# A language-model block on one core: order of work in the first group, at the scan's entry, and in routing

**Profile.** One profiled execution on the slowest core, in us unless ns is written; L12 is line 12 of the kernel. 1 busy time (PEld: TensorE's weight loads), 2 busy tenths in 40 slices (PEclk: granted clock), 3 DMA queues, 4 the chain that ended last, 5 costly groups with the idle time before them and its releaser, 6 DMA issues.

```text
span 820.8 us, 14841 instructions
## 1 busy us (share of the span) xinstructions
PE 716.8 (87%) x4834; PEld 617.4 (75%) x4835; DVE 532.8 (65%) x881; ACT 549.8 (67%) x833; POOL 486.0 (59%) x308
## 2 busy tenths in 40 slices
PE   2799956898899989998899865799999999999994
PEld 1344425787789878987799754699999999999993
DVE  2776678998999899988999758433333333333331
ACT  1369898999999999999999610444444444444430
POOL 6828405999999999999999800123333333333322
PEclk9899986999999999999999995799999999999998
DMA  5300010111111243114512316066221222222221
GB/s 123 66 2 2 2 41 17 60 54 39 55 51 52 91 160 106 46 62 142 154 49 101 125 52 155 26 187 186 38 33 32 37 38 38 38 32 33 37 32 20
DMA packets 46301, 53.65 MB, mean 65 GB/s; under 512 B 15952, under 2 KB 33808, under 8 KB 46128
## 3 DMA queue, kind: packets, MB, share of 16 engines
q1 hardware_dynamic: 38000, 40.74, 16.4%
q0 software_dynamic: 8256, 12.33, 9.1%
HBM read 43.61 MB, written 9.44 MB: 65 GB/s over the span
## 4 chain that ended last, share of the span: by engine, by line
PE 62%; ACT 21%; DVE 8%; POOL 3%; issue 3%; DMA 2%; POOLq 0%; DVEq 0%; ACTq 0%
PE bank L1341 47%; ACT arena L756 9%; ACT arena L762 9%; PE bank L1435 7%; PE bank L1447 6%; PE bank L1611 1%; DMA h_res<-in_embedding,id_u 1%; DVE arena L963 1%; DVE arena L1067 1%; POOL h_res L453 1%; POOL rows_sb L533 1%; POOL arena L549 1%; PE bank L1456 1%; DMA out<-rows_sb,to_u 0%; PE bank L1359 0%
## 5 line engine op out<-in xcount | busy, mean ns | idle before, releaser
L1067 DVE TENSOR_TENSOR_SCAN arena<-arena,bank 128x512 f32<-128x512 f32 x170 | 199.0, 1206 | 9.6 <-POOL g_own L533 3.2
L1435 PE MATMUL bank<-ident,arena 128*128 128x128 f32 x1024 | 160.3, 281 | 30.0 <-ACT arena L756 21.6
L756 ACT ACTIVATE arena<-arena 128x512 f32<-128x512 f32 x256 | 181.4, 711 | 5.3 <-PE bank L1435 4.5
L762 ACT ACTIVATE arena<-arena 128x508 f32<-128x508 f32 x256 | 180.2, 706 | 2.9 <-DVE arena L1060 2.9
L581 POOL DMA_INDIRECT out<-rows_sb,to_u x39 | 61.9, 1587 | 174.3 <-DVE from_u L1256 81.8
L1435 PEld LDWEIGHTS bank<-ident,arena 128*128 128x128 f32 x1024 | 120.8, 144 | 53.3 <-issue 24.6
L1341 PEld LDWEIGHTS bank<-xT,arena 128*128 128x128 f32 x1248 | 147.6, 194 | 4.8 <-ACT hT L857 1.9
L1341 PE MATMUL bank<-xT,arena 128*128 128x128 f32 x1248 | 148.1, 278 | 2.2 <-ACT xT L844 2.2
L533 POOL TENSOR_TENSOR rows_sb<-hT,c_bc 128x1024 f32<-128x1024 f32 x43 | 102.3, 2378 | 38.0 <-DVE hT L1067 36.1
L1067 DVE TENSOR_TENSOR_SCAN hT<-arena,bank 128x512 f32<-128x512 f32 x86 | 101.3, 1205 | 7.0 <-POOL rows_sb L533 2.3
L533 POOL TENSOR_TENSOR g_own<-arena,c_bc 128x1024 f32<-128x1024 f32 x43 | 102.3, 2379 | 5.3 <-DVE arena L1067 3.7
(11 more groups left out here) (213 smaller groups left out, 1011.9 us busy)
## 6 DMA issues: line engine op xcount, KB each, us to landing
c_bc<-c_rows SPq DMA_DIRECT2D x64, 256.0 KB, 3.2
arena<-in_w SPq DMA_DIRECT2D x16, 1024.0 KB, 6.7
expert_in<-hact SPq DMA_DIRECT2D x4, 512.0 KB, 4.6
out<-h_res SPq DMA_DIRECT2D x4, 512.0 KB, 5.3
arena<-in_w_in SPq DMA_DIRECT2D x1, 1024.0 KB, 5.2
h_res<-in_b SPq DMA_DIRECT2D x1, 1024.0 KB, 9.3
rows_sb<-expert_in,from_u POOLq DMA_INDIRECT x39, 2.8
out<-rows_sb,to_u POOLq DMA_INDIRECT x39, 3.8
```

The costliest lines, as they stand in the source:

```text
L756: nc.scalar.activation(wT[:, q % WSL, j, :], dtuT[:, j, :], ACT.Copy, scale=bT[:, j, q:q + 1]).then_inc(s["wT_ready"], 1)
L762: nc.scalar.activation(seqs(decay[u % ASL])[:, :, 1:L], seqs(dt_sb[:, g, d, :])[:, :, 1:L], ACT.Exp, scale=a_sb[:, d, n:n + 1]).then_inc(s ...
L1067: nc.vector.tensor_tensor_scan(h_buf[u % HSL], decay[u % ASL], dbt_ps[u % DSL][:, :], 0.0, ALU.mult, ALU.add).then_inc(s["scan_ready"], 1)
L1435: ins = nc.tensor.transpose(dbt_ps[u % DSL][:, bass.ts(j, P)], wT[:, q % WSL, j, bass.ts(d, P)], ident[:, :])
```

**Starting point.**

| | before |
|---|---|
| median of 3 runs (lowest to highest) | 822.38 us (821.78 to 823.06) |
| profiled execution, its own time | 822.55 us |
| span in the profile | 820.8 us |
| busy PE / DVE / ACT / POOL | 716.8 / 532.8 / 549.8 / 486.0 us |
| chain that ended last, by engine | PE 62%, ACT 21%, DVE 8%, POOL 3%, issue 3%, DMA 2% |

**Reference program.**

```python
# 16 sequences of 128 tokens, width 256; inner width 512, 16 states, 8 experts, top 2
h = embedding[x]
h = h + mamba(layernorm(h))     # inside: u = layernorm(its input), residual = its input
    # xc, z = split(norm(u) @ W_in.T)
    # xconv = silu(conv_b + sum_k shifted(xc, k) * conv_w[:, k])          4 taps
    # dt, B, C = split(xconv @ W_xproj.T);  dt = softplus(dt @ W_dt.T + b_dt)
    # h_t = exp(dt * A) * h_(t-1) + dt * B * xconv;   y = (h * C).sum + xconv * Dskip
    # out = (y * silu(z)) @ W_out.T + residual
x = layernorm(h)
probs = softmax(x @ router_w.T)                       # 2048 tokens x 8
p, i = top_k(probs, 2);  p = p / (p.sum() + 1e-8)
for e in range(8):
    out += cw[:, e] * (gelu(x @ w1[e].T + b1[e]) @ w2[e].T + b2[e])
h = h + out
```

**Patch.** In the front, VectorE takes the residual of the first group first, then half of the convolution, then the statistics of the second group, then the other half; GpSimd does the first mask before the second gather, and the second group's roots before the fourth gather. At the scan's entry the first columns of four decay buffers are cleared before the last two softplus sums, and ScalarE makes the first four decays once those are cleared, without waiting for the last group's sums; the first group's turned inputs are copied between the last corrections. In routing, the maxima and their indices of the first three groups are taken in the scan, at steps 54 and 56 of the next group. The gates come from the exponentials of the two largest logits rather than from masked sums. Last, TensorE counts the taken rows after the first tile's up product instead of before its rows are turned, in bank 2 instead of bank 7, and VectorE adds the first bias before it uses the count.

```diff
@@ -89,6 +89,7 @@
     X2C_AT = [45, 49]
     LOGIT_AT = [46, 50]
     LOGC_AT = [47, 51]
+    TOP_AT, TOP_INDEX_AT = 54, 56
     DTU_AT = [42, 44, 46, 48]
     DTT_AT = [52, 54, 56, 57]
     DTC_AT = [53, 55, 57, 58]
@@ -283,7 +285,7 @@
             steps_spread b_turned bT_ready dtu_turned dtuT_ready wT_ready dbt_ready
             pool_turns dve_turns act_turns dtu_ready decay_ready scan_ready g_ready
             g_used y_even_out y_odd_out yT_ready skip_set yg_ready mix_ready h2_ready var3_ready rstd3_ready
-            x2_ready x2_stored h2_stored x2_turned x2T_ready logits_ready logits_read shifted
+            x2_ready x2_stored h2_stored x2_turned x2T_ready logits_ready logits_read topped shifted
             expo_ready hot_ready
             ranks_ready order_ready onehots_ready lists_ready warmed bias_in experts_ready from_ready
             xt_turned xT_ready up_ready biased hid_ready w1_moved down_ready
@@ -503,16 +505,16 @@
             gather(0)
             pool.wait_ge(s["ok_ready"], 1)
             roots(0)
+            mask(0)
             gather(1)
-            mask(0)
+            gather(2)
+            roots(1)
             pool.wait_ge(s["weights_in"], 16 * LOADS)
             pool.wait_ge(s["rows_clear"], 2)
             strips = wxp_sb.rearrange("p k (s r) -> p k s r", r=STRIP)
             nc.gpsimd.tensor_copy(strips[:, :, 1:ND, 0:R],
                                   strips[:, :, 0:1, 0:R].broadcast_to([P, ND, ND - 1, R])).then_inc(s["steps_spread"], 1)
-            gather(2)
             gather(3)
-            roots(1)
             mask(1)
             roots(2)
             mask(2)
@@ -758,7 +760,7 @@
 
             def decay_of(u):
                 g, n, d = u // STEP_TILES, u // ND % NS, u % ND
-                act.wait_ge(s["scan_ready"], u - ASL + 1) if u >= ASL else act.wait_ge(s["columns_clear"], ASL)
+                act.wait_ge(s["scan_ready"], u - ASL + 1) if u >= ASL else act.wait_ge(s["columns_clear"], u + 1)
                 nc.scalar.activation(seqs(decay[u % ASL])[:, :, 1:L], seqs(dt_sb[:, g, d, :])[:, :, 1:L],
                                      ACT.Exp, scale=a_sb[:, d, n:n + 1]).then_inc(s["decay_ready"], 1)
 
@@ -787,13 +789,13 @@
             for w in range(W_LEAD // 2):
                 with_b(w)
             act.wait_ge(s["dt_ready"], DT_POOL)
-            act.wait_ge(s["dt2_ready"], DT_DVE)
             for u in range(DECAY_LEAD // 2):
                 decay_of(u)
             for w in range(W_LEAD // 2, W_LEAD):
                 with_b(w)
             for u in range(DECAY_LEAD // 2, DECAY_LEAD):
                 decay_of(u)
+            act.wait_ge(s["dt2_ready"], DT_DVE)
             for g in range(NG):
                 for v in range(STEP_TILES):
                     u = g * STEP_TILES + v
@@ -838,6 +840,8 @@
 
             act.wait_ge(s["shifted"], 1)
             nc.scalar.activation(ex, ex, ACT.Exp).then_inc(s["expo_ready"], 1)
+            act.wait_ge(s["shifted"], 2)
+            nc.scalar.activation(ex2, ex2, ACT.Exp).then_inc(s["expo_ready"], 1)
 
             def xT_copy(i):
                 act.wait_ge(s["xt_turned"], i + 1)
@@ -953,23 +957,26 @@
                         op0=ALU.mult, op1=ALU.add))
                 chain.settle()
 
+            def conv_pair(g, pair):
+                for back in range(1, TAPS):
+                    for d in (2 * pair, 2 * pair + 1):
+                        if back == 1:
+                            dve.wait_ge(s["conv_started"], g * ND + d + 1)
+                        x, acc = seqs(x_ps[d][:, :]), seqs(conv_acc[:, d, :])
+                        ins = nc.vector.scalar_tensor_tensor(
+                            out=acc[:, :, back:L], in0=x[:, :, 0:L - back],
+                            scalar=convw_sb[:, d, TAPS - 1 - back:TAPS - back], in1=acc[:, :, back:L],
+                            op0=ALU.mult, op1=ALU.add)
+                        if back < TAPS - 1:
+                            chain.then(ins)
+                        else:
+                            ins.then_inc(s["conv_done"], 1)
+                    if back < TAPS - 1:
+                        chain.settle()
+
             def convs(g):
-                for pair in range(ND // 2):
-                    for back in range(1, TAPS):
-                        for d in (2 * pair, 2 * pair + 1):
-                            if back == 1:
-                                dve.wait_ge(s["conv_started"], g * ND + d + 1)
-                            x, acc = seqs(x_ps[d][:, :]), seqs(conv_acc[:, d, :])
-                            ins = nc.vector.scalar_tensor_tensor(
-                                out=acc[:, :, back:L], in0=x[:, :, 0:L - back],
-                                scalar=convw_sb[:, d, TAPS - 1 - back:TAPS - back], in1=acc[:, :, back:L],
-                                op0=ALU.mult, op1=ALU.add)
-                            if back < TAPS - 1:
-                                chain.then(ins)
-                            else:
-                                ins.then_inc(s["conv_done"], 1)
-                        if back < TAPS - 1:
-                            chain.settle()
+                conv_pair(g, 0)
+                conv_pair(g, 1)
 
             def corrections(g):
                 dve.wait_ge(s["exp_ready"], g + 1)
@@ -1018,14 +1025,19 @@
                 nc.vector.tensor_tensor(dt_sb[:, NG - 1, half, :], dt_sb[:, NG - 1, half, :], sp_l[:, half, :],
                                         ALU.add).then_inc(s["dt2_ready"], 1)
 
+            def clear_columns(slots):
+                for k in slots:
+                    nc.vector.memset(seqs(decay[k])[:, :, 0:1], 0.0).then_inc(s["columns_clear"], 1)
+
             first_statistics(0)
             first_statistics(1)
             first_norms(0)
             first_norms(1)
-            statistics_in(1)
             residual_in(0)
             dve.wait_ge(s["first_in"], 16 * FIRST_LOADS)
-            convs(0)
+            conv_pair(0, 0)
+            statistics_in(1)
+            conv_pair(0, 1)
             norms_in(1)
             statistics_in(2)
             residual_in(1)
@@ -1049,15 +1061,18 @@
             first_dtu()
             corrections(2)
             add_up(2)
-            first_dtuT()
             for h in range(2):
                 last_corrections(h)
+                if h == 0:
+                    first_dtuT()
+            dve.wait_ge(s["ln_ready"], NG + 1)
+            chain.settle()
+            clear_columns(range(DECAY_LEAD))
             for h in range(2):
                 last_add_up(h)
             dve.wait_ge(s["dt_ready"], DT_POOL)
             dve.wait_ge(s["dt2_ready"], DT_DVE)
-            for k in range(ASL):
-                nc.vector.memset(seqs(decay[k])[:, :, 0:1], 0.0).then_inc(s["columns_clear"], 1)
+            clear_columns(range(DECAY_LEAD, ASL))
 
             def scan_of(u):
                 dve.wait_ge(s["decay_ready"], u + 1)
@@ -1092,6 +1107,16 @@
                 for j in (2 * half, 2 * half + 1):
                     nc.vector.tensor_scalar(x2[:, j, :], o_ps[:, bass.ts(j % 2, C)], mvh[:, j, 0:1],
                                             rstdh[:, j:j + 1], ALU.subtract, ALU.mult).then_inc(s["x2_ready"], 1)
+
+            def tops(g):
+                dve.wait_ge(s["logits_read"], 2 * g + 2)
+                for i in range(g * GT, g * GT + GT):
+                    nc.vector.max(top8[:, i, :], lg[:, i, :]).then_inc(s["topped"], 1)
+
+            def top_indices(g):
+                dve.wait_ge(s["topped"], g * GT + GT)
+                for i in range(g * GT, g * GT + GT):
+                    chain.then(nc.vector.max_index(idx8[:, i, :], top8[:, i, :], lg[:, i, :]))
 
             for g in range(NG):
                 for v in range(STEP_TILES):
@@ -1104,6 +1129,10 @@
                         statistics(g - 1, STATS_AT.index(v))
                     if g > 0 and v in NORM_AT:
                         third_norm(g - 1, NORM_AT.index(v))
+                    if g > 0 and v == TOP_AT:
+                        tops(g - 1)
+                    if g > 0 and v == TOP_INDEX_AT:
+                        top_indices(g - 1)
             def last_gated(d):
                 dve.wait_ge(s["yT_ready"], (NG - 1) * ND + d + 1)
                 nc.vector.tensor_tensor(yg[:, d, :], zgate[:, NG - 1, d, :], last_turn_ps[d][:, :],
@@ -1136,14 +1165,12 @@
                                         ALU.subtract, ALU.mult).then_inc(s["x2_ready"], 1)
 
 
-            dve.wait_ge(s["logits_read"], 2 * NG)
-            for i in range(SEQS):
-                chain.then(nc.vector.max(top8[:, i, :], lg[:, i, :]))
-            chain.settle()
+            tops(NG - 1)
+            dve.wait_ge(s["topped"], SEQS)
             nc.vector.tensor_tensor(ex, lg[:, :, :], top8[:, :, 0:1].broadcast_to([P, SEQS, E]),
                                     ALU.subtract).then_inc(s["shifted"], 1)
-            for i in range(SEQS):
```

(71 more changed lines are left out.)

**Effect.** Change in run time: -1.2%.

| | before | after |
|---|---|---|
| median (lowest to highest) | 822.08 us (821.18 to 823.06), 4 executions | 810.56 us (809.83 to 815.43), 4 executions |
| ratio after / before, 95% interval | | 0.9877 (0.9861 to 0.9893) |
| profiled execution, its own time | 822.55 us | 809.83 us |
| its span and mean granted clock | 820.8 us, 0.956 | 808.1 us, 0.969 |
| busy PE / DVE / ACT / POOL | 716.8 / 532.8 / 549.8 / 486.0 us | 713.0 / 531.3 / 549.5 / 486.0 us |

The medians are 11.5 us apart (1.2%), against a forecast of 9.2. The four executions of the kernel after are not one cluster: 809.83, 810.07 and 811.04 us had a mean granted clock of 0.969, and 815.43 us had 0.963. That matters further down. The profiled pair is 12.7 us apart.

What follows compares the result with a forecast made beforehand. Four places set the end in turn: VectorE in the first group, VectorE and ScalarE at scan entry, VectorE in routing, TensorE from the first expert tile. 2.8 + 2.4 + 3.2 + 1.7 - 0.9 = 9.2 us: 813.2 us, range 810.4 to 816.8.

Steps and rivals of the forecast that it cites:

- First group: Front: mask ahead of the gather lets VectorE's residual use idle time; convolutions end 2.8 us earlier, TensorE hands this down.
- Scan entry: Start of the scan: decays made beside the sums free ScalarE 2.9 us earlier, VectorE reaches scan 0 0.9 earlier; 2.4 taken.
- Routing: VectorE's routing chain: maxima and index searches leaving it save 2.5 us, gates 0.9, one subtraction comes in; 3.2 us net.
- First tile: Experts' start: first rows 2.5 us sooner, count mostly hidden in 1.9 us of waiting between first and second tile; 1.7 us.
- Charge for the maxima in the scan: Scan: 24 vector instructions enter, 0.85 us in each of three groups, on a nearly full VectorE; 0.9 us charged in all.
- The rival: Scan: maxima wait in VectorE's order for logits, each group loses some 3.5 us; time 823.7 us; chance of slower 0.02.

**Why the prediction was right in direction and where its terms missed.**

The kernel went from 822.08 to 810.56 us, ratio 0.9877 (0.9861 to 0.9893), 11.5 us by the medians, where 9.2 were forecast. The main cause is the new order in the first group: with that part alone the kernel took 816.08 us against 822.36, 6.3 us less. In its trace 2.7 us of this are order and 3.6 us are TensorE's clock. The two other parts, each alone, gave 2.1 us (the scan's entry) and 2.7 us (routing); the three make 11.1 of the 11.5.

**First group, forecast 2.8 us: mis-sized, 6.3 us measured.** The forecast let VectorE do the residual and half of the convolution while the gather is under way, and handed 2.8 us down to TensorE. This mechanism stood, and so did its size: with the new order alone TensorE turned the second group's rows from 35.30 us instead of 38.02, 2.7 us, and in the kernel after from 34.59, 3.4 us. The failed step was to pass the lead on unchanged, "TensorE, fed back to back from there on, hands this down". TensorE had idled 4.9 us before this work, its granted clock fell to 0.50 (1.2 GHz) inside the gap, and the work began at that clock; with the gap cut to 2.0 us it stayed at 1.00 (2.4 GHz). That gave 1.9 us at once, and 1.7 more when a second slow stretch near 75 us did not occur. Both signs could be read before: the same eight turns took 1.94 us after this gap and 0.88 us later on, and the clock stood at 0.50 for the 2 us from 38. The Trainium skill, TensorE: Matmul & The Clock Gate, "What's actually happening", has the clock set by how busy the engine has lately been; this trace agrees, at 0.50 after the gap. The proof that the clock is a cost of its own is a kernel in which nothing was reordered and 40 useless turns filled the gap: the clock stayed at 1.00, and the time fell by 2.9 us (ratio 0.9970, 0.9955 to 0.9985). The second slow stretch seems to hang on the same gap: the traces of the three kernels with the old gap have one in the front, two near 75 us and one at its end, and the five kernels without that gap have none there. By what path it does is not shown.

**Scan entry, forecast 2.4 us: held.** Alone it gave 2.1 us (820.28 us; ratio 0.9977, 0.9968 to 0.9987). The first scan came only 0.6 us earlier relative to the front, where 0.9 was forecast, but the first group's scan, which ScalarE paces, was done 2.2 us earlier. Together with the front the profiled execution gained 3.3 us in this place. The other 1.1 us go with a stretch of low clock between 186 and 207 us, at 0.83 to 0.86 over ten microseconds: all five traces without both changes have it, and the three traces with both do not. Why is not shown.

**Routing, forecast 3.2 us: held.** VectorE's chain was 3.3 us shorter, in the kernel after and with the routing change alone, which took 820.24 us (ratio 0.9965, 0.9950 to 0.9980), 2.7 us less. In the profiled execution of the kernel after the clock took 1.6 us back just before this chain (the last turns and the sixteen products of the logits in 4.09 us instead of 2.52), and gave 1.0 back in the order products. The forecast had neither. The loss is not the routing change's: with that alone the logits took 1.86 us as before, and with the old routing they took 3.14 us when only the scan's entry was changed and 3.33 us with front and entry changed. What sends the clock down there is open.

**First tile, forecast 1.7 us: failed.** The first rows were turned 2.5 us sooner, as said. But the forecast saw the count as hidden in 1.9 us of waiting between the first and second tile. It put 1.84 us of work and a turn there, so the second tile followed the first 0.9 us later than it did before, and its up product then ran in part at the low clock, 5.39 us instead of 3.83; in the seven traces with the count ahead of the first tile that product always took 3.83. The lead fell from 15.2 us back to 12.7, the value it had ahead of the first tile. With the count put back, the profiled execution was 0.9 us shorter in span (807.2 for 808.1), but the times (808.91 to 817.41 us) spread too far to tell the two apart. The move is worth nothing that could be shown.

**Charge for the maxima in the scan, forecast 0.9 us: 0.4.** The first two groups that carry them lost nothing: the lead stood at 10.3 to 10.4 us from 217 to 392 us. Only in the last group did they stand in the chain. The rival, in which each group loses some 3.5 us, did not come about.

So most of the surplus over the forecast is TensorE's clock in the front, less the first tile. That the sum came out near is in part luck: a missed gain of 3.6 us in the front stands against 1.7 us in the first tile that did not come and 1.6 us lost in the logits. The median lies 0.2 us above the low end of the forecast range (810.4), and two of the four executions lie below it.

What stays open is the clock's choice. The kernel after had one execution in four at 815.43 us with a mean clock of 0.963 where the others had 0.969, and the front's order and the early decays together, without the rest, had two near 812 us and three near 817. The moment of the clock's change does differ between traces: in three kernels with the same old front, the 24 products behind the gap took 11.35, 11.37 and 11.99 us. The Trainium skill, TensorE: Matmul & The Clock Gate, "What's actually happening", says that the moment of the change differs from run to run of one kernel. The spread here, 5 us between executions of one program with mean clocks of 0.968 and 0.962, would fit that, but no trace of a slower execution was taken, and so it is not shown in which stretch they lose.

**What to carry to other kernels.**

Where TensorE waits ahead of a long run of products, read the granted clock of the windows behind the wait as well as the wait: shortening the gap here gave 2.7 us by order and 3.6 by clock. Compare the duration of one operation in two places of the same trace (eight turns in 1.94 and in 0.88 us) before carrying a lead over unchanged, and test the clock by itself: fill the gap and reorder nothing. And moving work off the start of a pipeline pays only if its new place has room: look at what stands between the first and the second item, not at the first alone.

**What the runs showed of the hardware that was not expected.**

- Adding 4.5 us of useless turns of 128x128 in f32 to TensorE's queue made the kernel 2.9 us faster, since the clock stayed at 1.00 where it had been 0.50 to 0.75.
- One program had two clusters of times 5 us apart (the front's order and the early decays, without the rest: 811.98 and 812.32, and 817.10 to 817.59 us), with mean clocks of 0.968 and 0.962; the kernel with the front alone had executions within 0.3 us of one another.
- Four turns of 128x128 on TensorE took 0.85 us near 200 us in the kernel before and 0.44 to 0.66 us elsewhere in the same scan: even inside a stage that looks evenly full, the granted clock was 0.83 over ten microseconds, with TensorE busy for 8.03 of them.
